# Splitting the row maxima by their upper halves, and moving the last additions to GpSimd, in a cross-attention and mixture-of-experts kernel

## The chip, the cores and the metric

The kernel runs on one core of one Trainium2 chip. The metric is the device time of one execution in microseconds. Three runs of the kernel before gave 481.38, 478.58 and 481.82 us (median 481.38). Another execution was taken by the hardware profiler; it took 478.88 us.

## The reference

The work is one layer of a small model over x and ctx, both 32 x 128 x 128 in f32.

```
x   = x + attention(layernorm(x), ctx, ctx)          # 16 heads of 8, softmax(Q K^T / sqrt 8) V, then Wo
xf  = layernorm(x) as 4096 rows of 128
top_logits, top_idx = top_k(xf @ w_g.T, 2)           # 8 experts
probs = softmax(top_logits)
rank  = place of a row among the rows of its expert (all first choices, then all second ones)
valid = rank < 1280
h   = relu(rows of each expert @ c_fc) ** 2
y   = h @ c_proj
out = x + sum over the two choices of probs * valid * y
```

The softmax subtracts the maximum of each row of scores before the exponential. The kernel does so by a matmul that adds the negative maximum to the scores in PSUM. It needs the maximum to full precision but uses bf16 operands, so it splits the maximum into three bf16 parts whose sum is the f32 number.

## The kernel before, in words

The program has three stages.

**Attention, some 40 to 290 us.** A block is one of 32 sequences of 128 rows. A written schedule (`steps`, j from -2 to 35) works on several blocks at once; each engine has its own `step(j)`, a fixed order of pieces that wait on semaphores. In step j:

- TensorE computes scores for the maxima of block j+2 in four chunks (L1278), the scores for the exponential of block j (L1292) with the maxima added (L1293), the product with V (L1305), and small pieces of blocks j-1 to j-3: the context turned back and forth (L1314, L1319), the output rows (L1325), the normed rows turned (L1338) and the logits (L1343). Between its second and third chunks of scores it turns the split maxima of block j+1 (`maxima_turned`, L1332).
- VectorE (DVE) takes the maxima (L972) and splits them (`negative_max`, L1042, L1045, L1049, L1052). The split has four operations: the negative maximum as bf16, the rest in f32, the rest as bf16, and the last rest as bf16. It also adds the residual (L1018), takes its statistics (L1026, L1033), and makes the normed rows (L1061) and the top choices (L1001, L1007).
- ScalarE (ACT) does the exponentials (L744) and copies the turned maxima out of PSUM into `nT` (L754). The logits of TensorE wait for that copy, as they share bank 7. Before that copy it keeps the normed rows (L766), and in some steps stages a group's rows (L784) or casts a projection (L721).
- GpSimd (POOL) makes inverse deviations (L593, L596), the third parts of K and Q (L522, L527), adds a bias (L516), computes slots of a group, and issues the scatter of rows to the experts' slots (L646).

**Experts, some 308 to 449 us.** 40 chunks of 256 rows, TensorE back to back.

**The end, 456 to 477 us.** SyncE reads the scattered results in eight groups of 512 KB (L474). Each group holds, for four blocks, the result of the first choice and of the second. ACT multiplies the first choice by its probability (L881). DVE multiplies the second choice by its probability and adds it to `xr`, one block at a time (`scalar_tensor_tensor`, L1198), and then adds the weighted first choices of all four blocks in one operation (L1202). SyncE then stores the group (L477, 256 KB).

The arrays at the change are `mxt` (maxima, f32), `nrem` (rest, f32), `nparts_pad` (three bf16 parts in 48 of 128 columns), `pick` (a constant 0/1 selection that multiplies the parts), `xr` (the residual), and `ya` (the groups read back, lying in `v_all` and `rows`).

Of the kernel before, what the change touches and what calls it, by code (L numbers as in the profile page):

```python
# [35 lines left out]
P = 128  # L36
# [26 lines left out]
def xattn_moe_kernel(nc, x, ctx, Wq, bq, Wk, bk, Wv, bv, Wo, bo, w_g, c_fc, c_proj, out):  # L63
# [38 lines left out]
    with ExitStack() as es:  # L102
# [52 lines left out]
        va = [sb(f"va{i}", [P, H, VW]) for i in range(2)]  # L155
        mxt = [sb(f"mxt{i}", [P, H]) for i in range(2)]
        nrem = sb("nrem", [P, H])
        nparts_pad = sb("nparts_pad", [P, P], BF16)
        nparts = nparts_pad[:, 0:3 * H].rearrange("p (t h) -> p t h", t=3)
        nT = [sb(f"nT{i}", [KC, S], BF16) for i in range(4)]  # L160
# [59 lines left out]
        def part_of_room2(n):  # L220
# [13 lines left out]
            xbo xT_ps cT_ps xT_out cT_out q_ps k_ps v_ps q1 k1 qr_done kr_done q2 k2 q3 k3 v_out q_put k_put  # L234
            s1 mx n1 nr n2 n3 nT_ps nT_out nT_clear pick_made s2 ex av va_in av_out nat rec cn_done cnT_ps cnT_out wo_ps
            x1_done st_done mv_done vare_done rstd_done xs_done x1_kept xs_kept xsT_ps xsT_out lg top_done
# [66 lines left out]
        def live(b):  # L303
            return 0 <= b.base < B
# [178 lines left out]
        def _(pool):  # L483
# [63 lines left out]
            for part in range(3):  # L547
                pool.wait_ge(s["pick_made"], part)
                pool.affine_select(out=pick[:], in_=pick[:], compare_op=ALU.not_equal, fill=1.0, base=-H * part,
                                   pattern=[[-1, H], [0, S]], channel_multiplier=1).then_inc(s["pick_made"], 1)  # L550
# [141 lines left out]

            chunks(pool, scatter, 2)


# [190 lines left out]
        def _(dve):  # L886
# [78 lines left out]
            def maxes(b, c):  # L965
                if not live(b):
                    return
                dve.wait_ge(s["s1"], b.times(4, c + 1))
                if c == 0:

                    need(dve, s["nr"], b.times(1, -1))
                dve.tensor_reduce(mxt[b.base % 2][:, HC * c:HC * c + HC],  # L972
                                  bank[c % 2][:].rearrange("p (h k) -> p h k", h=HC), AX.X, ALU.max
                                  ).then_inc(s["mx"], 1)
# [59 lines left out]

            def negative_max(b, part):

                if not live(b):
                    return
                if part == 0:
                    need(dve, s["nT_ps"], b.times(1))  # L1040
                    dve.wait_ge(s["mx"], b.times(4, 4))
                    dve.tensor_scalar(nparts[:, 0, :], mxt[b.base % 2][:], -1.0, None, ALU.mult).then_inc(s["n1"], 1)  # L1042
                if part == 1:
                    dve.wait_ge(s["n1"], b.times(1, 1))
                    dve.scalar_tensor_tensor(out=nrem[:], in0=mxt[b.base % 2][:], scalar=-1.0, in1=nparts[:, 0, :],  # L1045
                                             op0=ALU.mult, op1=ALU.subtract).then_inc(s["nr"], 1)
                if part == 2:
                    dve.wait_ge(s["nr"], b.times(1, 1))
                    dve.tensor_copy(nparts[:, 1, :], nrem[:]).then_inc(s["n2"], 1)  # L1049
                if part == 3:  # L1050
                    dve.wait_ge(s["n2"], b.times(1, 1))
                    dve.tensor_tensor(nparts[:, 2, :], nrem[:], nparts[:, 1, :], ALU.subtract).then_inc(s["n3"], 1)  # L1052

# [36 lines left out]
            def step(j):  # L1090
                g, u, before_g = projecting(j)
                q = counted(j)
                ahead, last, second, third = j + 2, j + (-1), j + (-2), j + (-3)
                negative_max(j + 1, 0)
                maxes(ahead, 0)
                negative_max(j + 1, 1)
                residual(second)
                negative_max(j + 1, 2)
                if q is not None:
                    one_hot_group(q)  # L1100
                negative_max(j + 1, 3)
                residual_statistics(second)
# [90 lines left out]
            for g in range(NG):  # L1193
                y = ya[g]
                dve.wait_ge(ya_in[g], 16)
                for t in range(G):
                    b = G * g + t
                    dve.scalar_tensor_tensor(out=xr[:, b, :], in0=y[:, 1, t, :], scalar=prob[:, 1, b:b + 1],  # L1198
                                             in1=xr[:, b, :], op0=ALU.mult, op1=ALU.add).then_inc(s["added"], 1)
                dve.wait_ge(s["added"], G * (g + 1))  # L1200
                dve.wait_ge(s["weighted"], G * (g + 1))
                dve.tensor_tensor(xr[:, G * g:G * (g + 1), :], xr[:, G * g:G * (g + 1), :], y[:, 0], ALU.add  # L1202
                                  ).then_inc(s["summed"], 1)


        @block.tensor
        def _(pe):
# [119 lines left out]
            def maxima_turned(b):  # L1327
                pe.wait_ge(s["n3"], b.times(1, 1))
                if b.base < 4:
                    need(pe, s["nT_out"], b.base)  # L1330
                need(pe, s["xsT_out"], b.times(1, -3))
                pe.transpose(bank[7][:, 0:S // 2].bitcast(BF16), nparts_pad[:], identb[:]).then_inc(s["nT_ps"], 1)  # L1332

# [151 lines left out]
```

## Time and profile before

| | |
|---|---|
| median of three runs | 481.38 us |
| lowest, highest | 478.58, 481.82 us |
| profiled execution | 478.88 us |
| its span, first to last instruction | 477.1 us |
| busy: TensorE, DVE, ACT, POOL | 369.1, 295.6, 247.3, 252.8 us |
| mean granted TensorE clock | 0.92 |

Times in the rows are in microseconds from the start of the span, durations marked as mean are in nanoseconds. PE is TensorE's matmul, PEld its weight load. `[0.21 <-DVE x]` behind a row says that the engine was idle for 0.21 us before it and what ended that. Matmuls are pipelined: a row's duration is longer than the distance to the next one.

### The profile page before, as it was taken

The page shows a single profiled execution, that of the slowest core. Times are in us where ns is not written, and L with a number is a line of the kernel's source. Part 1 is how long each engine was busy: PE and PEld are TensorE (multiplying, and loading weights), DVE is VectorE, ACT ScalarE, POOL GpSimd, SP SyncE. Part 2 cuts the span into 40 slices and gives each one's busy share as a digit, 9 for nine tenths or more (in the row PEclk, how much of TensorE's full clock was granted, in tenths as well). Part 3 has the DMA queues.
Part 4 walks back from the last instruction along what each step waited for, and adds up shares of the span by engine and source line. Part 5 has one row for each costly group of instructions (what it writes and reads, how often), then busy time and mean ns, then how long its engine had stood idle before and what let it go on. Part 6 is the DMA issues. An engine that isn't in the chain of part 4 may idle for free. (4 is left out here: it accounts for less than half of the span.)

```text
span 477.1 us, 12698 instructions
## 1 busy us (share of the span) xinstructions
PE 369.1 (77%) x4281; PEld 321.0 (67%) x4281; DVE 295.6 (62%) x888; ACT 247.3 (52%) x652; POOL 252.8 (53%) x426
## 2 busy tenths in 40 slices
PE   2453799999999998989988920099999999999700
PEld 1332577787877776777766610099999999999700
DVE  6741778888879788787856320054555564655547
ACT  2112066776677677666646521045565555655344
POOL 3826323241676767676547677415555565555610
PEclk9999999999999999999979755579999999999965
DMA  5979969998773959758720101233424333341168
GB/s 147 355 203 191 283 215 292 268 258 182 153 163 110 214 124 189 157 100 197 159 78 30 38 28 34 64 105 101 136 74 121 102 88 107 95 122 47 33 256 273
DMA packets 80262, 70.29 MB, mean 147 GB/s; under 512 B 6365, under 2 KB 68071, under 8 KB 80208
## 3 DMA queue, kind: packets, MB, share of 16 engines
q1 hardware_dynamic: 75600, 61.20, 51.9%
q0 software_dynamic: 4608, 8.40, 5.6%
q8 instruction: 30, 0.49, 0.4%
q14 instruction: 24, 0.20, 0.1%
HBM read 31.50 MB, written 39.26 MB: 148 GB/s over the span
## 5 line engine op out<-in xcount | busy, mean ns | idle before, releaser
L688 POOL DMA_INDIRECT result_d<-rows x80 | 77.7, 971 | 71.6 <-ACT rows L870 43.9
L972 DVE TENSOR_REDUCE mxt<-bank 128x4 f32<-128x512 f32 x128 | 87.1, 683 | 24.3 <-PE bank L1278 23.1
L744 ACT ACTIVATE pr<-bank 128x512 f32<-128x512 f32 x128 | 76.2, 597 | 34.2 <-PE bank L1293 33.8
L1456 PE MATMUL bank<-w,v_all 128*128 128x128 f32 x640 | 77.7, 275 | 0.0
L1456 PEld LDWEIGHTS bank<-w,v_all 128*128 128x128 f32 x640 | 74.7, 192 | 0.0
L646 POOL DMA_INDIRECT slots_d<-stage,slotig x64 | 64.7, 1011 | 17.9 <-issue 17.9
L1292 PE MATMUL bank<-qs,ks 96*128 96x128 bf16 x512 | 70.7, 224 | 1.1 <-issue 1.1
L1293 PE MATMUL bank<-nT,pick 96*128 96x128 bf16 x512 | 70.5, 223 | 0.0
L1166 DVE SCALAR_TENSOR_TENSOR v_all<-bank,v_all 128x512 f32<-128x512 f32 x80 | 54.6, 690 | 21.8 <-ACT v_all L862 20.8
L862 ACT ACTIVATE v_all<-bank 128x512 f32<-128x512 f32 x80 | 47.8, 597 | 17.2 <-PE bank L1422 12.9
L1292 PEld LDWEIGHTS bank<-qs,ks 96*128 96x128 bf16 x512 | 55.0, 108 | 0.2 <-ACT pr L744 0.2
L1278 PE MATMUL bank<-ks,qs 96*128 96x128 bf16 x512 | 52.0, 229 | 3.7 <-DVE mxt L972 2.0
L1293 PEld LDWEIGHTS bank<-nT,pick 96*128 96x128 bf16 x512 | 51.3, 100 | 1.9 <-issue 1.3
L1158 DVE TENSOR_TENSOR bTl<-bank,bTh 128x256 fp32r<-128x256 f32 x40 | 17.0, 425 | 54.9 <-ACT bTh L856 52.0
L1420 PE MATMUL bank<-bTh,w1h 128*128 128x256 f32 x160 | 49.4, 309 | 0.0
L1421 PE MATMUL bank<-bTh,w1l 128*128 128x256 f32 x160 | 45.9, 287 | 0.0
L1422 PE MATMUL bank<-bTl,w1h 128*128 128x256 f32 x160 | 45.8, 286 | 0.0
L1278 PEld LDWEIGHTS bank<-ks,qs 96*128 96x128 bf16 x512 | 37.4, 102 | 12.2 <-issue 11.1
L1305 PE MATMUL bank<-pr,va 128*32 128x128 f32 x1024 | 44.5, 289 | 0.2
L593 POOL TENSOR_SCALAR vare<-mv 128x1 f32<-128x1 f32 x32 | 7.4, 230 | 64.7 <-DVE mv L1033 64.5
L870 ACT COPY rows<-bank 128x256 f32<-128x256 f32 x40 | 14.9, 372 | 44.1 <-PE bank L1456 44.1
L1430 PE MATMUL bank<-ident,rows 128*128 128x128 f32 x80 | 16.1, 285 | 25.4 <-DMA rows<-slots_d 25.4
(150 smaller groups left out, 741.4 us busy)
## 6 DMA issues: line engine op xcount, KB each, us to landing
slots_d<-empty SPq DMA_DIRECT2D x40, 264.0 KB, 6.8
qs<-q_stack_d SPq DMA_DIRECT2D x16, 384.0 KB, 6.1
ks<-k_stack_d SPq DMA_DIRECT2D x16, 384.0 KB, 7.6
rows<-slots_d SPq DMA_DIRECT2D x40, 132.0 KB, 2.8
result_d<-zeros SPq DMA_DIRECT2D x8, 512.0 KB, 8.3
k_stack_d<-kp SPq DMA_DIRECT2D x8, 384.0 KB
q_stack_d<-qp SPq DMA_DIRECT2D x8, 384.0 KB
w<-in_L_ffn_c_fc SPq DMA_DIRECT2D x9, 256.0 KB
```

Of the source, the lines that this page charges most:

```text
L646: pool.indirect_dma_start(slots_d, bass.IndirectOffsetOnAxis(ap=slotig[:, t, k:k + 1], axis=0), stage[:, k, t, :], None, bounds_check=E * ...
L688: pool.indirect_dma_start(result_d, bass.IndirectOffsetOnAxis(ap=br[v % (2 * NCH)][:, t, D:D + 1].bitcast(I32), axis=0), ys[v % NCH][:, t, ...
L744: act.activation(pr[c][:], bank[2 + c % 2][:], ACT.Exp, scale=SCALE).then_inc(s["ex"], 1)
L862: act.activation(hr[v % 2][:, half * HB:(half + 1) * HB], bank[2 + 2 * (v % 2) + half][:], ACT.Relu).then_inc(s["hr_done"], 1)
L972: dve.tensor_reduce(mxt[b.base % 2][:, HC * c:HC * c + HC], bank[c % 2][:].rearrange("p (h k) -> p h k", h=HC), AX.X, ALU.max).then_inc(s[ ...
L1166: dve.scalar_tensor_tensor(out=sq[v % 2][:, cols], in0=bank[2 + 2 * (v % 2) + half][:], scalar=0.0, in1=hr[v % 2][:, cols], op0=ALU.max, o ...
L1278: mm = pe.matmul(bank[c % 2][:, h * S:(h + 1) * S], q_[:, cols], k_[:, cols], start=True, stop=True)
L1292: pe.matmul(to, k_[:, cols], q_[:, cols], start=True, stop=False)
L1293: mm = pe.matmul(to, pick[:, head, :], nT[b.base % 4][:], start=False, stop=True)
L1420: pe.matmul(out_, wh, bh, start=first, stop=False)
L1421: pe.matmul(out_, wl, bh, start=False, stop=False)
L1456: mm = pe.matmul(bank[6 + i][:, t * D:(t + 1) * D], sq[i][:, f * CH + t * P:f * CH + (t + 1) * P], w2[w][:, f * D:(f + 1) * D], start=f == ...
```

## The change

The maxima and their rests now lie in one f32 tile `mr` (128 columns, two buffers): columns 0 to 15 the maxima, 16 to 31 the first rest, 32 to 47 the second. The three bf16 parts are no longer written: `high` is a view of the upper 16 bits of each f32 word, every second bf16 of the tile. Each rest is what is left when the upper half of the word before is subtracted. So the split takes two operations (`first_rest`, `second_rest`) in place of four. The sign goes into the constant `pick`, filled with -1 in place of 1. TensorE turns the strided view `high`. At the end, the eight additions of the weighted first choices go from DVE to POOL, behind its last scatter.

```diff
-        mxt = [sb(f"mxt{i}", [P, H]) for i in range(2)]
-        nrem = sb("nrem", [P, H])
-        nparts_pad = sb("nparts_pad", [P, P], BF16)
-        nparts = nparts_pad[:, 0:3 * H].rearrange("p (t h) -> p t h", t=3)
+        mr = [sb(f"mr{i}", [P, P]) for i in range(2)]
+        high = [m[:].bitcast(BF16).rearrange("p (n two) -> p n two", two=2)[:, :, 1] for m in mr]
...
-                pool.affine_select(out=pick[:], in_=pick[:], compare_op=ALU.not_equal, fill=1.0, base=-H * part,
+                pool.affine_select(out=pick[:], in_=pick[:], compare_op=ALU.not_equal, fill=-1.0, base=-H * part,
...
             chunks(pool, scatter, 2)
+
+            for g in range(NG):
+                own = xr[:, G * g:G * (g + 1), :]
+                pool.wait_ge(s["weighted"], G * (g + 1))
+                pool.wait_ge(s["added"], G * (g + 1))
+                pool.tensor_tensor(own, own, ya[g][:, 0], ALU.add).then_inc(s["summed"], 1)
...
-                    need(dve, s["nr"], b.times(1, -1))
-                dve.tensor_reduce(mxt[b.base % 2][:, HC * c:HC * c + HC],
+                    need(dve, s["nT_ps"], b.times(1, -1))
+                dve.tensor_reduce(mr[b.base % 2][:, HC * c:HC * c + HC],
...
-            def negative_max(b, part):
...
-                if part == 0:
-                    need(dve, s["nT_ps"], b.times(1))
-                    dve.wait_ge(s["mx"], b.times(4, 4))
-                    dve.tensor_scalar(nparts[:, 0, :], mxt[b.base % 2][:], -1.0, None, ALU.mult).then_inc(s["n1"], 1)
-                if part == 1:
-                    dve.wait_ge(s["n1"], b.times(1, 1))
-                    dve.scalar_tensor_tensor(out=nrem[:], in0=mxt[b.base % 2][:], scalar=-1.0, in1=nparts[:, 0, :],
-                                             op0=ALU.mult, op1=ALU.subtract).then_inc(s["nr"], 1)
-                if part == 2:
-                    dve.wait_ge(s["nr"], b.times(1, 1))
-                    dve.tensor_copy(nparts[:, 1, :], nrem[:]).then_inc(s["n2"], 1)
-                if part == 3:
-                    dve.wait_ge(s["n2"], b.times(1, 1))
-                    dve.tensor_tensor(nparts[:, 2, :], nrem[:], nparts[:, 1, :], ALU.subtract).then_inc(s["n3"], 1)
+            def first_rest(b):
...
+                dve.wait_ge(s["mx"], b.times(4, 4))
+                dve.tensor_tensor(mr[i][:, H:2 * H], mr[i][:, 0:H], high[i][:, 0:H], ALU.subtract).then_inc(s["r1"], 1)
+
+            def second_rest(b):
...
+                dve.wait_ge(s["r1"], b.times(1, 1))
+                dve.tensor_tensor(mr[i][:, 2 * H:3 * H], mr[i][:, H:2 * H], high[i][:, H:2 * H], ALU.subtract
+                                  ).then_inc(s["r2"], 1)
...
-                negative_max(j + 1, 0)
+                first_rest(j + 1)
                 maxes(ahead, 0)
-                negative_max(j + 1, 1)
+                second_rest(j + 1)
                 residual(second)
-                negative_max(j + 1, 2)
                 if q is not None:
                     one_hot_group(q)
-                negative_max(j + 1, 3)
                 residual_statistics(second)
...
-                dve.wait_ge(s["added"], G * (g + 1))
-                dve.wait_ge(s["weighted"], G * (g + 1))
-                dve.tensor_tensor(xr[:, G * g:G * (g + 1), :], xr[:, G * g:G * (g + 1), :], y[:, 0], ALU.add
-                                  ).then_inc(s["summed"], 1)
...
-                pe.wait_ge(s["n3"], b.times(1, 1))
+                pe.wait_ge(s["r2"], b.times(1, 1))
...
-                pe.transpose(bank[7][:, 0:S // 2].bitcast(BF16), nparts_pad[:], identb[:]).then_inc(s["nT_ps"], 1)
+                pe.transpose(bank[7][:, 0:S // 2].bitcast(BF16), high[b.base % 2], identb[:]).then_inc(s["nT_ps"], 1)
```

DVE's order within one attention step, before. The row of `mxt<-bank` is a chunk's maxima, the next rows are the split of the block before it with the residual between.

```order
L1042 TENSOR_SCALAR nparts_pad<-mxt 128x16 [waits mx,nT_ps]
L972 TENSOR_REDUCE mxt<-bank 128x4 [waits nr,s1]
L1045 SCALAR_TENSOR_TENSOR nrem<-mxt,nparts_pad 128x16 [waits n1]
L1018 TENSOR_TENSOR x_1<-bank,xr 128x128 [waits xs_done,x1_kept,wo_ps]
L1049 CAST nparts_pad<-nrem 128x16 [waits nr]
L1052 TENSOR_TENSOR nparts_pad<-nrem,nparts_pad 128x16 [waits n2]
L1026 BN_STATS st<-x_1 128x6 [waits mv_done,x1_done]
```

The same place of the changed program (line numbers are its own):

```order
L1044 TENSOR_TENSOR mr<-mr 128x16 [waits mx]
L975 TENSOR_REDUCE mr<-bank 128x4 [waits nT_ps,s1]
L1052 TENSOR_TENSOR mr<-mr 128x16 [waits r1]
L1021 TENSOR_TENSOR x_1<-bank,xr 128x128 [waits xs_done,x1_kept,wo_ps]
L1029 BN_STATS st<-x_1 128x6 [waits mv_done,x1_done]
```

The last part of the split now stands where the second operation stood, ahead of the residual; two operations between the residual and its statistics are gone.

DVE's last rows, before: the end's last two groups.

```order
L1198 SCALAR_TENSOR_TENSOR xr<-rows,prob,xr 128x128 [waits ya_in6]
L1198 SCALAR_TENSOR_TENSOR xr<-rows,prob,xr 128x128 x3
L1202 TENSOR_TENSOR xr<-xr,rows 128x512 [waits weighted,added]
L1198 SCALAR_TENSOR_TENSOR xr<-rows,prob,xr 128x128 [waits ya_in7]
L1198 SCALAR_TENSOR_TENSOR xr<-rows,prob,xr 128x128 x3
L1202 TENSOR_TENSOR xr<-xr,rows 128x512 [waits weighted,added]
```

and POOL's last rows of the changed program, which before ended with its last scatter:

```order
L686 DMA result_d<-rows 8192x128 [waits y_out]
L686 DMA result_d<-rows 8192x128
L697 TENSOR_TENSOR xr<-xr,v_all 128x512 [waits added,weighted] x4
L697 TENSOR_TENSOR xr<-xr,rows 128x512 [waits added,weighted] x4
```

The additions stand behind POOL's last scatter of results, and DVE's multiplications of a group no longer wait for the addition of the group before.

## Rows read from the trace of the kernel before

**Rows 1.** The chain of waits that ended last: start, us, what; its end.

```profile
456.94 5.35 DMA v_all<-result_d
...
473.60 0.69 DVE xr L1202
```

**Rows 2.** Waits, 60 to 258 us: waiter, releaser, us, times, longest.

```profile
PE bank L1343 <- ACT nT L754: 6.8, 11, 1.0
...
PEld bank L1332 <- DVE nparts_pad L1052: 4.4, 10, 1.1
PEld bank L1338 <- DVE xs L1061: 3.4, 10, 0.5
```

**Rows 3.** Lines: one removed operation; count, busy us, mean ns, idle before.

```profile
L1049 DVE CAST nparts_pad<-nrem 128x16 bf16<-128x16 f32 x32 | 5.3, 167 | 0.1
```

**Rows 4.** Timeline of one step, DVE and TensorE's weight load: start, us, what.

```profile
117.49 0.17 DVE L1045 SCALAR_TENSOR_TENSOR nrem<-mxt,nparts_pad 128x16 f32<-128x16 f32 x1
...
117.57 0.28 DVE L1018 TENSOR_TENSOR x<-bank,xr 128x128 f32<-128x128 f32 x1
...
118.05 0.17 DVE L1052 TENSOR_TENSOR nparts_pad<-nrem,nparts_pad 128x16 bf16<-128x16 f32 x1
118.14 0.28 DVE L1026 BATCH_NORM_STATS2 st<-x 128x6 f32<-128x128 f32 x1
118.27 0.10 PEld L1332 LDWEIGHTS bank<-identb,nparts_pad 128*128 128x128 bf16 x1 [0.21 <-DVE nparts_pad L1052]
```

**Rows 5.** Timeline of a step that stages a group.

```profile
131.36 1.14 ACT L784 COPY stage<-rows 128x512 f32<-128x512 f32 x2
...
132.81 0.36 PE L1343 MATMUL bank<-wgT,xsT 128*128 128x8 f32 x2 [0.72 <-ACT nT L754]
...
133.28 0.75 DVE L928 SCALAR_TENSOR_TENSOR kr<-bank,bk_col,kp 128x512 f32<-128x512 f32 x1 [0.72 <-ACT kp L707]
```

**Rows 6.** Timeline of POOL behind the last blocks.

```profile
268.78 0.22 POOL L593 TENSOR_SCALAR vare<-mv 128x1 f32<-128x1 f32 x1 [1.95 <-DVE mv L1033]
```

**Rows 7.** Timeline of DVE and POOL where they meet.

```profile
64.86 1.15 POOL L522 TENSOR_TENSOR kp<-kr,kp 128x512 bf16<-128x512 f32 x1
...
65.42 0.63 DVE L1045 SCALAR_TENSOR_TENSOR nrem<-mxt,nparts_pad 128x16 f32<-128x16 f32 x1
...
150.04 1.18 POOL L522 TENSOR_TENSOR kp<-kr,kp 128x512 bf16<-128x512 f32 x1
150.04 1.22 DVE L1042 TENSOR_SCALAR nparts_pad<-mxt 128x16 bf16<-128x16 f32 x1
...
151.50 1.05 POOL L508 TENSOR_TENSOR rstdA<-vareA,mhalf 128x4 f32<-128x4 f32 x1
...
151.78 0.16 DVE L1045 SCALAR_TENSOR_TENSOR nrem<-mxt,nparts_pad 128x16 f32<-128x16 f32 x1
```

**Rows 8.** Timeline of the end.

```profile
459.84 1.14 DVE L1198 SCALAR_TENSOR_TENSOR xr<-v_all,prob,xr 128x128 f32<-128x128 f32 x4 [8.57 <-DMA v_all<-result_d]
461.17 0.69 DVE L1202 TENSOR_TENSOR xr<-xr,v_all 128x512 f32<-128x512 f32 x1 [0.19 <-ACT v_all L881]
...
468.88 1.28 ACT L881 ACTIVATE rows<-rows,prob 128x128 f32<-128x128 f32 x4 [0.15 <-DMA rows<-result_d]
...
473.60 0.69 DVE L1202 TENSOR_TENSOR xr<-xr,rows 128x512 f32<-128x512 f32 x1
```

**Rows 9.** Line 516: POOL additions of the same size; ns min/median/max.

```profile
L516 POOL TENSOR_TENSOR xr<-xr,bo_all x8: 1261/1270/1282, 11.2 to 188.7; 128x512 f32<-128x512 f32 x8
```

**Rows 10.** Windows of the end; last columns: clock, DMA share, GB/s.

```profile
472.00:473.00 1.00, 0.00 (x0) 0.00 (x0) 1.00 (x4) 0.00 (x0) 0.00 (x0) 0.50 1.05 314
...
474.00:475.00 1.00, 0.00 (x0) 0.00 (x0) 0.29 (x1) 0.00 (x0) 0.00 (x0) 0.50 0.38 109
```

**Rows 11.** Lines: weight load of a turned f32 tile.

```profile
L1338 PEld LDWEIGHTS bank<-ident,xs 128*128 128x128 f32 x32 | 4.7, 148 | 10.3 <-DVE xs L1061 9.7 <-issue 0.5
```

**Rows 12.** Windows near 240 us; PE busy first, granted clock third from the end.

```profile
240.00:248.00 8.00, 7.08 (x76) 5.70 (x76) 2.94 (x14) 2.30 (x8) 2.82 (x3) 0.57 0.16 50
```

More of the change, by code:

```diff
@@ L234, in xattn_moe_kernel @@
             xbo xT_ps cT_ps xT_out cT_out q_ps k_ps v_ps q1 k1 qr_done kr_done q2 k2 q3 k3 v_out q_put k_put
-            s1 mx n1 nr n2 n3 nT_ps nT_out nT_clear pick_made s2 ex av va_in av_out nat rec cn_done cnT_ps cnT_out wo_ps
+            s1 mx r1 r2 nT_ps nT_out nT_clear pick_made s2 ex av va_in av_out nat rec cn_done cnT_ps cnT_out wo_ps
             x1_done st_done mv_done vare_done rstd_done xs_done x1_kept xs_kept xsT_ps xsT_out lg top_done
@@ L1033, in residual_moments @@
                 dve.bn_aggr(mv[:], st[:]).then_inc(s["mv_done"], 1)
-            def negative_max(b, part):
+            def first_rest(b):
                 if not live(b):
                     return
-                if part == 0:
-                    need(dve, s["nT_ps"], b.times(1))
-                    dve.wait_ge(s["mx"], b.times(4, 4))
-                    dve.tensor_scalar(nparts[:, 0, :], mxt[b.base % 2][:], -1.0, None, ALU.mult).then_inc(s["n1"], 1)
-                if part == 1:
-                    dve.wait_ge(s["n1"], b.times(1, 1))
-                    dve.scalar_tensor_tensor(out=nrem[:], in0=mxt[b.base % 2][:], scalar=-1.0, in1=nparts[:, 0, :],
-                                             op0=ALU.mult, op1=ALU.subtract).then_inc(s["nr"], 1)
-                if part == 2:
-                    dve.wait_ge(s["nr"], b.times(1, 1))
-                    dve.tensor_copy(nparts[:, 1, :], nrem[:]).then_inc(s["n2"], 1)
-                if part == 3:
-                    dve.wait_ge(s["n2"], b.times(1, 1))
-                    dve.tensor_tensor(nparts[:, 2, :], nrem[:], nparts[:, 1, :], ALU.subtract).then_inc(s["n3"], 1)
+                i = b.base % 2
+                dve.wait_ge(s["mx"], b.times(4, 4))
+                dve.tensor_tensor(mr[i][:, H:2 * H], mr[i][:, 0:H], high[i][:, 0:H], ALU.subtract).then_inc(s["r1"], 1)
+            def second_rest(b):
+                if not live(b):
+                    return
+                i = b.base % 2
+                dve.wait_ge(s["r1"], b.times(1, 1))
+                dve.tensor_tensor(mr[i][:, 2 * H:3 * H], mr[i][:, H:2 * H], high[i][:, H:2 * H], ALU.subtract
+                                  ).then_inc(s["r2"], 1)
             def normed(b):
```

## The prediction

> **What bounds the kernel now.** I read the chain of waits first, as its end is the end of the program. It finishes with DVE's last addition of weighted first choices, 473.60 to 474.29, behind a load of 5.35 us [rows 1]; the last store takes the remaining 2.8 us of the 477.1 us span. So the additions that move to POOL lie on the path. In that stage DVE works without a pause: four multiply-adds of a block take 1.14 us, the addition 0.69, and with a small overlap a group takes 1.77 us, eight of them from 459.84 to 474.29 [rows 8]. ACT needs 1.28 us for a group, and the last of the eight loads lands only at 468.88 [rows 8].
>
> For the attention stage I read who waits for whom. TensorE is busy nearly throughout, and what matters are its stops: for the last part of the split maxima 4.4 us in 10 stops, for the copy nT by ACT 6.8 us in 11, for the normed rows of DVE 3.4 us in 10 [rows 2]. The reader is to see there that three different engines end these stops, and that they follow each other within a step, so a stop that goes may come back at the next. The expert stage is untouched.
>
> **The attention stage, part by part.** Two small DVE operations per block go, the cast (mean 167 ns, [rows 3]) and one of the two that made parts; the other two change their form and stay where they were. All of them have 16 columns, where the fixed part rules, so I take the new ones at the old durations. At 32 blocks the removed busy time is 32 x (0.167 + 0.17) = 10.8 us of DVE. DVE is not what bounds the stage; what counts is when things get ready.
>
> - The turned maxima. The second rest now stands where the rest stood, which ended at 117.66; before, TensorE waited for the part that ended at 118.22, and stopped for 0.21 us [rows 4]. So the parts are ready some 0.5 us earlier, and most of the 4.4 us of stops can go.
> - Where that comes back. The logits of the next block wait for ACT's copy of these maxima, and ACT first finishes what its own queue holds: in a step that stages a group, two copies of 1.14 us stand ahead of it and TensorE stops 0.72 us at the logits [rows 5]. A stop that goes in front of that one is given back to it. Such steps, and those with a projection's cast ahead of the copy, are about half.
> - The normed rows. Between the residual and its statistics two operations go, but the statistics read the residual's result, which is there only 0.28 us after 117.57, so they start about 0.2 us earlier and not 0.34 [rows 4]. In steps where DVE then waits for ACT's projection (0.72 us, [rows 5]) even this is lost. In about nine steps TensorE's stop for the normed rows shrinks, by 0.2 us each: 1.5 us of the 3.4.
> - Together: some 0.9 us in the first blocks, where nothing stands behind the stop, 1.2 us in the steps where ACT has nothing ahead of its copy, 1.5 us for the normed rows: 3.3 us with rounding, between nothing and 7.8 (both groups of stops gone, [rows 2]). It reaches the end, because POOL's last scatters begin after a wait of 1.95 us for DVE's statistics [rows 6] and so come earlier with the blocks.
> - The strided view as weights: the load of the contiguous bf16 tile takes 0.10 us [rows 4], that of an f32 tile, which reads as many bytes' width as the strided view spans, 0.148 [rows 11]. 32 x 0.05 = 1.6 us at most, nothing at least; it begins ahead of its matmul, so I take nothing.
>
> **The end.** Without contention POOL would add a group in 1.27 us [rows 9], a little under ACT's 1.28 us, so it would follow ACT. With 0.1 us to take up each group, as DVE needs now (461.07 to 461.17, [rows 8]), its eight additions would end at 461.1 + 8 x 1.37 = 472.1, against 474.29: 2.2 us earlier. The DMA engines leave no more: they are full from 472 to 473 and have room only behind that, 0.38 of 474 to 475 [rows 10].
>
> But the two engines would now work at the same time, both on operands in SBUF. Where they met before, DVE's subtraction of 16 columns (two inputs in SBUF, normally 0.165 us) took 0.63 us: it began at 65.42 and ended at 66.05, when POOL's subtraction of 512 columns had ended at 66.01. A second one, a single-input operation, took 1.22 us beside POOL's 1.18 [rows 7]. Yet beside POOL's power of 4 columns, 1.05 us long, the same DVE subtraction took 0.16 [rows 7]: what blocks is POOL's reading of a long row, not its being busy. The multiply-adds of the end have two inputs in SBUF and the moved additions have 512 columns, so I take it that they exclude each other. Of the blocked 0.165 us all but 0.03 passed before POOL's end, so 0.13 us per turn overlaps. Then: first four multiply-adds 1.13, eight additions at 1.27 = 10.16, seven times (1.13 - 0.13) = 7.0. Last addition: 459.84 + 18.3 = 478.1, 3.8 us later than now. Ends for this: 2.2 us earlier (no exclusion) and 4.7 later (exclusion with no overlap at all, 459.84 + 1.13 + 10.16 + 7 x 1.13 = 479.0).
>
> The Trainium skill, page SBUF — State Buffer, section Who interferes with whom, says that a DVE instruction with two SBUF inputs contends with a GpSimd instruction that reads SBUF, and that the one that comes second is fully blocked. It speaks against this change; by it the sum would be the later end, 4.7 us, and by the row's overlap 3.8. The trace agrees with it in one row of one meeting [rows 7].
>
> **Sum.** -3.3 + 3.8 = +0.5 us on the profiled execution of 478.88, so 479.4. The three runs average 480.6, 1.7 above that execution (their median 2.5 above); with the average's offset I forecast **481 us**, no change. One per cent, 4.8 us, is about what a measurement of this kernel can tell, as its runs lie 3.2 us apart.
>
> **Rivals.**
>
> - No exclusion at the end (the one row of rows 7 is something else, for instance POOL's own short stall). Then 3.3 + 2.2 = 5.5 us less: 475.1. For it: multiply-adds are short and leave gaps. Against: both meetings of rows 7. Chance 0.18.
> - POOL is starved, and it gets slower. DVE's four multiply-adds of a group run without a pause [rows 8]; if none of them lets POOL in between, POOL gets its turn only when DVE waits for a load, so its additions gather behind DVE's last work. DVE ends at 468.88 + 1.13 = 470.0, then up to eight additions of 1.27 plus a gap of 0.06: 480.6, 6.3 us later. If the attention stage gives back nothing beside it, 486.9. It decides from whether POOL's first addition starts before DVE's second group is done. Chance 0.08.
> - The attention stage gives nearly all its stops back to TensorE (7.8 us) beside exclusion: 480.6 - 7.8 + 3.8 = 476.6. Against: rows 5. Chance 0.08.
> - The split does not shorten anything, since each step is paced by ACT's queue: 480.6 + 3.8 = 484.4, within 1%. Chance 0.12, and my forecast holds the remaining 0.54.
>
> **Numbers.** The granted clock can move any case: it fell to 0.57 on the mean of 240 to 248 us [rows 12], after stops of TensorE, and a program with other stops may meet this elsewhere; 2 us either way. The range reaches from the case without exclusion, 475.1 (half of it is left out below 475), to 486.5, the starved case with little gain: **474.8 to 486.5**. Own range of the forecast: 478 to 484. Faster by over 1% (below 476.6): 0.14 of the case without exclusion and 0.04 of the full gain, 0.18. Slower by over 1% (above 486.2): 0.08. Within: 0.74.
>
> **What would show it.** In the changed profile: the additions on POOL take 1.27 us and DVE's multiply-adds in groups of four come to about 2.4 us instead of 1.14, the last addition ends some 18 us after the first load has landed (my exclusion), or 12 us after (rival one), or all additions follow DVE's end in a row (rival two). TensorE's stops for the maxima go from 4.4 us to under 1, its stops for nT grow, those for the normed rows shrink by a third to a half; block to block the steps shorten by 0.1 us on average. I am wrong if POOL's additions and DVE's multiply-adds overlap with neither stretched, or if the last scatter of rows to slots begins no earlier than before.

## The result, and the profile after

| | before | after |
|---|---|---|
| median | 476.34 us (19 runs, 473.44 to 481.82) | 482.57 us (19 runs, 478.73 to 483.77) |
| profiled execution, its span | 478.88, 477.1 us | 482.18, 480.4 us |
| mean granted clock of the profile | 0.920 | 0.921 |

The ratio of the times is 1.0126, with an interval from 1.0105 to 1.0148: the change makes the kernel slower by 6.0 us. The forecast was no change, at 481 us. The time of 482.57 lies near it only because the forecast was laid on a high basis: the three runs shown before averaged 480.6, and over 19 runs the kernel before takes 476.34. That is luck. In the forecast's own terms, the sum said +0.5 us and the chip said +6.0.

The chain of waits of the changed kernel ends in a place that the prediction had not looked at (start, us, what):

```profile
456.33 1.14 DVE xr L1197 x4
457.48 9.95 DVE xr L1197 x18
467.69 4.43 DVE xr L1197 x9
472.23 1.29 POOLq L102
```

Before, the chain ended with DVE's last addition [rows 1]; here its last piece is POOL's sequencer at L102, which is the program's closing barrier. What each engine does there stands in the rows of that line (duration in ns, minimum, median, maximum; start in us):

```profile
L102 DVEq DRAIN  x1: 6047/6047/6047, 466.1 to 466.1; - x1
L102 POOLq DRAIN  x1: 7920/7920/7920, 472.2 to 472.2; - x1
...
L102 SPq DRAIN  x1: 13/13/13, 476.1 to 476.1; - x1
L102 SPq EVENT_SEMAPHORE  x1: 17/17/17, 480.3 to 480.3; - x1
```

A drain is the closing instruction of an engine, behind which it reports itself done. SyncE has seen the last store land and is through its drain at 476.1. It then does nothing until 480.3, because POOL's drain, issued while its last addition starts, goes on for 7.92 us. The waits of SyncE from 440 us on say the same (waiter, releaser, us, times, longest):

```profile
SPq L475 <- POOL xr L697: 14.3, 8, 2.5
SPq L102 <- PEq L102: 4.3, 1, 4.3
```

and in the kernel before:

```profile
SPq L102 <- PEq L102: 0.2, 1, 0.2
```

The engine named as releaser is only the last in the barrier's order; PE had been done since 447. The one that was late is POOL. Its last addition of 1.26 us starts at 472.25 and ends at 473.51, so its drain ends 6.6 us after its last work. Before, the drain had the same tail, but in another place:

```profile
L102 POOLq DRAIN  x1: 9335/9335/9335, 452.2 to 452.2; - x1
...
L102 SPq DRAIN  x1: 13/13/13, 476.9 to 476.9; - x1
```

POOL's last scatter ran from 453.91 to 454.88 there, and the drain ended at 461.5, again 6.6 us later, beside the loads and the additions. It cost nothing, because POOL had no work in the end stage. The change gives it some.

The additions themselves (timeline of POOL):

```profile
457.64 1.31 POOL L697 TENSOR_TENSOR xr<-xr,v_all 128x512 f32<-128x512 f32 x1 [6.37 <-ACT v_all L885]
459.77 1.26 POOL L697 TENSOR_TENSOR xr<-xr,v_all 128x512 f32<-128x512 f32 x1 [0.82 <-ACT v_all L885]
461.85 1.26 POOL L697 TENSOR_TENSOR xr<-xr,v_all 128x512 f32<-128x512 f32 x1 [0.82 <-DVE xr L1197]
...
472.25 1.26 POOL L697 TENSOR_TENSOR xr<-xr,rows 128x512 f32<-128x512 f32 x1 [0.82 <-DVE xr L1197]
```

and DVE's multiply-adds (all 16 of each half; ns, minimum, median, maximum):

```profile
L1197 DVE SCALAR_TENSOR_TENSOR xr<-v_all,prob,xr x16: 339/342/1371, 456.3 to 463.5; 128x128 f32<-128x128 f32 x16
L1197 DVE SCALAR_TENSOR_TENSOR xr<-rows,prob,xr x16: 337/340/1373, 463.7 to 471.8; 128x128 f32<-128x128 f32 x16
```

POOL takes an addition every 2.08 us with 0.82 idle between, and in each group but the first, one multiply-add in four takes 1.37 us in place of 0.34: it begins just behind the start of POOL's addition and ends 0.14 us after that addition's end. The two engines take turns. A group costs 2.08 us, where DVE alone took 1.77 [rows 8]. The 0.82 between POOL's additions are the last 0.14 of the blocked multiply-add, two more of them until 0.68, and 0.14 until POOL has taken up the finished group; in these DVE begins the next group's first.

So from the first multiply-add to the end of the span: before 459.84 to 477.1, 17.3 us; after 456.33 to 480.4, 24.1 us. Of the 6.8 us more, 2.7 are the turns (17.2 us to the last addition in place of 14.45), and 4.1 are the drain: the span ends 6.9 us behind the last addition, not 2.8.

In the attention stage the waits of TensorE from 60 to 258 us now read:

```profile
PE bank L1338 <- ACT nT L758: 9.3, 14, 2.2
PE bank L1314 <- DVE cn L993: 3.3, 5, 1.1
...
PEld bank L1314 <- DVE cn L993: 4.6, 5, 1.4
PEld bank L1333 <- DVE xs L1062: 4.1, 11, 0.7
...
PEld bank L1327 <- DVE mr L1052: 0.8, 2, 0.4
```

The stops for the maxima fell from 4.4 us to 0.8, those for nT grew from 6.8 to 9.3, those for the normed rows did not shrink (3.4 before, [rows 2]), and those for the normed context (`cn`) grew from 1.6 us in 5 stops of the weight load to 4.6 in 5.

### The profile page after: what moved, and what is told of

Its sections match the earlier page's. It is cut to its first block and busy times, and to the rows that moved or that the text cites. A ratio compares the mean times of both kernels' runs of the same rounds, so it can differ in the third digit from the quotient of the medians.

```text
span 480.4 us, 12603 instructions
## 1 busy us (share of the span) xinstructions
PE 362.4 (75%) x4281; PEld 318.5 (66%) x4281; DVE 291.5 (61%) x816; ACT 248.0 (52%) x652; POOL 263.0 (55%) x434
## 5 line engine op out<-in xcount | busy, mean ns | idle before, releaser
L975 DVE TENSOR_REDUCE mr<-bank 128x4 f32<-128x512 f32 x128 | 87.2, 683 | 26.2 <-PE bank L1273 24.8
L1288 PE MATMUL bank<-nT,pick 96*128 96x128 bf16 x512 | 69.2, 221 | 0.6 <-issue 0.6
L1287 PE MATMUL bank<-qs,ks 96*128 96x128 bf16 x512 | 69.2, 221 | 0.0
L1300 PE MATMUL bank<-pr,va 128*32 128x128 f32 x1024 | 43.1, 282 | 0.2
```

Of the source, the lines that this page charges most:

```text
L975: dve.tensor_reduce(mr[b.base % 2][:, HC * c:HC * c + HC], bank[c % 2][:].rearrange("p (h k) -> p h k", h=HC), AX.X, ALU.max).then_inc(s[" ...
L1287: pe.matmul(to, k_[:, cols], q_[:, cols], start=True, stop=False)
L1288: mm = pe.matmul(to, pick[:, head, :], nT[b.base % 4][:], start=False, stop=True)
```

## Experiments

Ratios are against runs of the kernel before on the same chip, with a 95% interval; 0.01 is 4.8 us. The differences in us are worked out from the ratios, which aren't quite the quotients of the medians (for e1 that would be 0.992). The kernel before had a median of 477.1 us beside e1 to e4, 477.3 beside e5 to e8 and 476.4 beside e9 to e11, so experiments of different groups are compared by their ratios.

### The two halves apart

**e1_split**: the changed kernel with the additions left on DVE.

```diff
-            for g in range(NG):
-                own = xr[:, G * g:G * (g + 1), :]
-                ...
-                pool.tensor_tensor(own, own, ya[g][:, 0], ALU.add).then_inc(s["summed"], 1)
...
+                dve.wait_ge(s["added"], G * (g + 1))
+                dve.wait_ge(s["weighted"], G * (g + 1))
+                dve.tensor_tensor(xr[:, G * g:G * (g + 1), :], xr[:, G * g:G * (g + 1), :], y[:, 0], ALU.add
+                                  ).then_inc(s["summed"], 1)
```

> Only the new split of the maxima; the last additions stay on DVE. Theory A (the end costs all of the loss, as the profiles show 24.1 us from the first landed load to the end of the span where before had 17.3, and the attention stage gives nearly nothing): 6.8 of the measured 6.0 us belong to the end, so this kernel is 0.8 us faster than before, ratio 0.998. Theory B (the prediction's attention gain was right): 3.3 us faster, ratio 0.993. Rival C (the new split costs time, since its two-input subtractions on SBUF meet GpSimd): slower by 1 us or more.

Measured: 473.3 us, ratio 0.9937 [0.9908, 0.9966], 3.0 us faster. The split is a gain, of the size that the forecast had given it; whether for its reasons is asked further down.

**e2_end**: the kernel before with only the additions moved to POOL (the lines above, taken from DVE and put on POOL).

> Only the move of the last additions to GpSimd; the old split stays. Theory A: slower than before by 6.8 us, ratio 1.014. Of this, 2.7 us lie ahead of the last addition (GpSimd and DVE exclude each other, a group takes 2.08 us) and 4.1 us behind it (GpSimd's closing drain of 6.6 us ends behind the last store). Theory B: since the attention stage would have hidden 3.3 us, 9.3 us slower, ratio 1.019.

Measured: 482.77 us, ratio 1.014 [1.0093, 1.0187], 6.7 us slower. The last addition ends at 472.96 and the span at 479.8, with SyncE waiting 4.3 us at the barrier again. The whole loss is in the end. The two halves sum to +3.7 us where the change gave +6.0; the intervals of the three ratios together allow that difference, and it stays without a cause.

### The drain

**e3_small_last**: the kernel before; POOL gets one more instruction, of 0.1 us, that waits for the last addition.

```diff
             chunks(pool, scatter, 2)
+            pool.wait_ge(s["summed"], NG)
+            pool.memset(mhalf[:], -0.5).then_inc(s["rt"], 1)
```

> The kernel before with one small GpSimd instruction (a memset of 128x4) that waits for the last addition of DVE. Theory drain (GpSimd's closing drain always takes 6.6 us from its last work, hidden before since that work ended 22 us ahead of the end): the span ends 0.2 + 6.6 + 0.2 = 7.0 us behind the last addition instead of 2.8, so 4.1 us slower, ratio 1.009. Rival (the drain was long only because of the eight additions of 128x512 or their meeting with DVE): no change, ratio 1.000.

Measured: 481.23 us, ratio 1.0107 [1.0073, 1.0141], 5.1 us slower, for an instruction of 0.1 us on which nothing depends. Its place, the drain's and SyncE's wait (timeline; line of the barrier; waits):

```profile
472.33 0.10 POOL L696 MEMSET mhalf<- 128x4 f32 x1 [19.35 <-DVE xr L1205]
```

```profile
L102 POOLq DRAIN  x1: 6753/6753/6753, 472.3 to 472.3; - x1
L102 SPq COMPARE_BRANCH  x1: 38/38/38, 474.7 to 474.7; - x1
```

```profile
SPq L102 <- PEq L102: 4.4, 1, 4.4
```

DVE's end stage is that of the kernel before, and there is no addition on POOL, so exclusion has no part in it. SyncE's wait for the drain is 4.4 us here, in the same place. Nor does the size of the work matter: the drain outlasts the last work by 6.6 us whether that was a scatter, an addition of 1.26 us or a memset of 0.10.

### Exclusion

**e4_psum**: the changed kernel, with the multiply-adds' first input in PSUM. Its output leaves the second choices out; it is there for its time alone.

```diff
-                    dve.scalar_tensor_tensor(out=xr[:, b, :], in0=y[:, 1, t, :], scalar=prob[:, 1, b:b + 1],
+                    dve.scalar_tensor_tensor(out=xr[:, b, :], in0=bank[t][:, 0:D], scalar=prob[:, 1, b:b + 1],
```

> The changed kernel, but DVE's multiply-adds of the end read their first input from PSUM banks 0 to 3 instead of the loaded second choices, so the output leaves those out; they have one input in SBUF. Theory exclusion through two SBUF inputs: DVE and GpSimd run side by side, a group takes GpSimd about 1.3 us instead of 2.08, the last addition ends some 12.3 us behind the first landing instead of 17.2, and the kernel is 4.9 us faster than the changed one, 1 us slower than before (the drain stays): ratio 1.002. Rival (GpSimd's 2.08 us cadence has another cause, such as hand-over of semaphores, 0.8 us each): a group stays at 2.08 us, ratio 1.013.

Measured: 476.78 us, ratio 0.9997 [0.9966, 1.0028]. The additions follow ACT, the multiply-adds are not stretched, and all three engines work at once (timeline):

```profile
465.73 1.26 POOL L697 TENSOR_TENSOR xr<-xr,rows 128x512 f32<-128x512 f32 x1
465.81 1.28 ACT L885 ACTIVATE rows<-rows,prob 128x128 f32<-128x128 f32 x4 [0.16 <-DMA rows<-result_d]
465.81 1.12 DVE L1197 SCALAR_TENSOR_TENSOR xr<-bank,prob,xr 128x128 f32<-128x128 f32 x4 [0.32 <-DMA rows<-result_d]
```

Four multiply-adds take 1.12 us beside an addition of 1.26. The last addition ends 11.8 us after the first multiply-add, not 17.2. With one of this operation's tensors out of SBUF there is no exclusion; with both in SBUF there is. The drain still ends the program here, 6.6 us after the last addition:

```profile
L102 POOLq DRAIN  x1: 7933/7933/7933, 467.1 to 467.1; - x1
```

By its own rows, this kernel's end (first multiply-add to end of span, 18.6 us) is 1.4 us longer than before although its last addition comes 2.7 us sooner. So even without any exclusion the end would have become no shorter.

**e5_first_half**: the changed kernel with only groups 0 to 3 added by POOL, 4 to 7 by DVE.

```diff
-            for g in range(NG):
+            for g in range(NG // 2):
...
+                if g >= NG // 2:
+                    dve.wait_ge(s["summed"], g)
+                    ...
+                    dve.tensor_tensor(xr[:, G * g:G * (g + 1), :], xr[:, G * g:G * (g + 1), :], y[:, 0], ALU.add
```

> The changed kernel, but GpSimd adds only groups 0 to 3 and DVE groups 4 to 7, as before the change. Theory (exclusion and closing drain are separate costs): GpSimd's last addition ends some 9 us behind the first landing and its drain 6.6 us later, ahead of the last store, so the drain costs nothing; four groups at 2.08 us and four at 1.77 put the last addition 15.5 us behind the first landing, 1.1 us later than all on DVE. Against the kernel with only the split (ratio 0.994) 1.1 us slower: ratio 0.996. Rival (the first half costs as much as the whole, by something at the hand-over): ratio 1.005 or more.

Measured: 476.49 us, ratio 0.9971 [0.9937, 1.0006]. POOL's drain starts at 466.1 and takes 7.93 us, so it ends at 474.0, before the last addition at 474.3, and is hidden. What is left is half of the exclusion: 15.8 us from the first multiply-add to the last addition, 1.4 more than before and 1.4 less than with all eight (some 0.2 of it is that DVE's own groups take 1.83 us there and not 1.77). Two kernels, one with the drain and no exclusion, one with half the exclusion and no drain, so separate the two costs of 2.7 and 4.1 us. These sizes are read from the rows; the ratios, with intervals of 0.003 to each side, confirm that neither kernel is as slow as the changed one, and no more.

### Where the split's three microseconds come from

DVE's small operations are fewer, and the last part is ready earlier. Each can be put back without the other.

**e7_rest_late**: e1 with the second rest behind the residual and the one-hot group, where the last part was made before.

```diff
-                second_rest(j + 1)
                 residual(second)
                 if q is not None:
                     one_hot_group(q)
+                second_rest(j + 1)
```

> The split alone, but the second rest stands behind the residual and the one-hot operations, where the last part stood before the change: two DVE operations fewer, but TensorE waits nearly as long for the maxima as before. If the gain of the split (3.0 us) is that the parts are ready earlier: half of it or less is left, ratio 0.997 or more. If it is DVE's shorter chain: the gain stays, ratio 0.994. If it is neither but the lucky place of clock falls: anywhere from 0.993 to 1.000 with block 0 to block 23 taking 154 to 155 us, as in all six profiles so far.

Measured: 473.85 us, ratio 0.9923 [0.9895, 0.9952].

**e8_spare_ops**: e1 with a cast and a subtraction of 16 columns into a tile that nothing reads, at the places of the two that went.

```diff
                 residual(second)
...
+                dve.tensor_copy(spare[:, 0:H], mr[...][:, H:2 * H]).then_inc(s["sp1"], 1)
                 if q is not None:
                     one_hot_group(q)
...
+                dve.tensor_tensor(spare[:, H:2 * H], mr[...][:, H:2 * H], spare[:, 0:H], ALU.subtract
+                                  ).then_inc(s["sp2"], 1)
```

> The split alone, with a cast and a subtraction of 16 columns into a spare tile put back where the old split had them: the parts are ready as early as with the split, but DVE's chain is as long as before. If the gain is in the earlier parts: it stays, ratio 0.994. If it is in DVE's shorter chain: ratio 0.998 to 1.000; TensorE's stops for the normed rows and the context then grow over the split alone.

Measured: 474.14 us, ratio 0.9929 [0.9895, 0.9963]. With either half taken away the gain stays.

**e9_late_and_spare**: both at once, so that DVE's chain is as long, and each part as late, as before; the views, the sign in the constant and the double buffer remain.

```diff
-                second_rest(j + 1)
...
+                    dve.tensor_tensor(spare[:, H:2 * H], mr[...][:, H:2 * H],
+                                      mr[...][:, 0:H], ALU.subtract).then_inc(s["sp2"], 1)
                 residual(second)
...
+                    dve.tensor_copy(spare[:, 0:H], mr[...][:, H:2 * H]).then_inc(s["sp1"], 1)
                 if q is not None:
                     one_hot_group(q)
...
+                second_rest(j + 1)
```

> The split with the adds left on DVE, but with the second rest at the place that it had before, and with two operations of DVE of the same size as the cast and the subtraction that the split drops, into a spare tile: DVE's chain of a step is as long as before and each part of the maxima as late. If the split's 3 us come from DVE reaching the maxima earlier, and one half of that is enough, taking both halves away gives the time before: ratio 0.998 to 1.0, and TensorE's weight loads for turned maxima wait again, about 4 us over 10 in the 60 to 236 us stretch. Rival: the gain isn't in that time at all (it is in the dropped wait of the second rest for the cast tile, or in less half-clock time): ratio 0.993, with those stops back all the same.

Measured: 476.24 us against 476.42, ratio 0.9985 [0.9951, 1.0019]. The gain is gone, as far as whole runs can tell it: by their ratios e9 and e1 are 2.3 us apart, and their intervals overlap by 0.0015. The stops for the turned maxima are back, as they were (waits, 60 to 236 us):

```profile
PEld bank L1336 <- DVE mr L1047: 4.9, 11, 1.1
```

So the gain needs one of the two halves, and either seems enough. The distances between the context rows on DVE (`cn<-bank,rden`, one row for each of the 32 blocks) say more. Between blocks 17 and 21 lie, in the kernel before, 27.05 us:

```profile
182.10 0.29 DVE L990 TENSOR_TENSOR cn<-bank,rden 128x128 f32<-128x128 f32 x1
...
209.15 0.29 DVE L990 TENSOR_TENSOR cn<-bank,rden 128x128 f32<-128x128 f32 x1
```

and in the changed kernel 26.55:

```profile
181.88 0.28 DVE L993 TENSOR_TENSOR cn<-bank,rden 128x128 f32<-128x128 f32 x1
...
208.43 0.29 DVE L993 TENSOR_TENSOR cn<-bank,rden 128x128 f32<-128x128 f32 x1
```

Read the same way, in us:

| blocks | before | after | e1 | e7 (shorter chain) | e8 (earlier rest) | e9 (neither) |
|---|---|---|---|---|---|---|
| 17 to 21 | 27.05 | 26.55 | 26.53 | 26.45 | 26.86 | 27.05 |
| 9 to 25 | 106.5 | 104.7 | 104.6 | 104.4 | 105.8 | 106.5 |
| 0 to 9 | 59.3 | 61.4 | 60.7 | 61.0 | 58.5 | 59.2 |
| 0 to 25 | 165.7 | 166.0 | 165.4 | 165.4 | 164.2 | 165.7 |

In blocks 9 to 25 the pace comes from DVE's shorter chain: e7, which has it, gains 2.1 us, e8, which has only the earlier rest, 0.7, and e9, with neither, nothing. But the kernels with the shorter chain lose most of this in the blocks before, and from block 0 to block 25 e1 is only 0.4 us ahead of the kernel before, and e8 1.5.

The rows show what the first blocks lose. The norm of the next group of blocks, four operations of DVE, ran beside POOL's subtraction of 512 columns without meeting it in the kernel before. It began 0.91 us ahead of it (timeline, DVE and POOL):

```profile
72.71 1.03 DVE L915 TENSOR_SCALAR xnA<-xr,mvA,rstdA 128x128 f32<-128x128 f32 x4
...
73.62 1.15 POOL L527 TENSOR_TENSOR qp<-qr,qp 128x512 bf16<-128x512 f32 x1
```

With the shorter chain it begins only 0.65 us ahead, and one of its four operations takes 1.20 us in place of 0.34 (e1):

```profile
72.23 1.88 DVE L913 TENSOR_SCALAR xnA<-xr,mvA,rstdA 128x128 f32<-128x128 f32 x4
...
72.88 1.15 POOL L525 TENSOR_TENSOR qp<-qr,qp 128x512 bf16<-128x512 f32 x1
```

From block 0's context to block 1's it is 7.21 us in e1 where it was 6.35, and the 0.86 more is what that operation lost. The same happens in two more of the five groups, at 98.8 and 125.7 us, and so in every kernel with the shorter chain; it happens in none of before, e2, e3, e8 and e9. That e8 gains as much as e1 in whole runs fits with it. The context stands behind the norm on DVE, and TensorE's stops for it in these steps grow from 0.51, 0.20 and 0.20 us to 1.37, 1.02 and 1.01. So the change brought a second exclusion, in a stage where nothing had been moved.

**e6_copy_first**: e1 with ACT's copy of the turned maxima ahead of its copies of the normed rows, of the group's rows and of the projection.

```diff
                 exps(j, 0)
+                maxima_out(j + 1)
                 keep_normed(j + (-3))
...
-                maxima_out(j + 1)
```

> The split alone, and ScalarE copies the turned maxima out ahead of keeping the normed rows, staging a group and casting a projection. Theory (TensorE's stops moved from the maxima to the logits, which wait for this copy, 7.5 us in 12 stops of the split-only profile): those stops go, the copy waits for TensorE instead, and the kernel is 2 to 5 us faster than with the split alone: ratio 0.985 to 0.99. Rival (the stops move on to the normed rows and the context, which DVE ends, or ScalarE now idles at the copy and its exponentials come later): no change against the split alone, ratio 0.994, or slower.

Measured: 476.1 us, ratio 0.9982 [0.9947, 1.0018]. The stops for nT are gone from TensorE's waits, and the time is not: it stops at the product with V instead (waits, 60 to 236 us; 5.5 us in 17 stops in e1):

```profile
PEld bank L1298 <- ACT pr L742: 12.4, 29, 1.3
```

ACT's queue holds the same work in another order, and its exponentials are now what is late. This is the way in which a stop comes back that the forecast had named, one step further on, and it costs the split's gain.

**e10_context_first** and **e11_late_context_first**: e1 and e7 with DVE's context ahead of the four operations of the next norm.

```diff
                 sums(last)
+                normal_context(last)
                 if u == 0 and g is not None:
                     norm(g)
-                normal_context(last)
```

> The split with the adds left on DVE, and in the steps in which both stand together the context's normalizing is given to DVE ahead of the four operations of the next step's norm. The stops of TensorE for the context (4.6 us over 5 and 3.3 over 5) should go. If they are TensorE's loss, 3 to 5 us come back: ratio 0.983 to 0.988 against the kernel before. Rival: the norm's normed rows are then late by the time of the context's operations, and the stops for them and for nT take the gain: ratio 0.993 as the split alone.

> As e10, with the second rest at its old late place. If the order of DVE's two norms is what costs, ratio 0.983 to 0.988; if the stops only change their name, ratio 0.992 to 0.994 as with the late rest alone.

Measured: 480.81 us, ratio 1.0083 [1.0043, 1.0122], and 479.47 us, ratio 1.0069 [1.0039, 1.0099]. Both expectations fell: the stops for the context are gone, and yet each is 7 us worse than its own base. The rows show one reason. In e1, in the last two of the five groups, the norm's four operations take 1.02 us and end just when POOL's subtraction of 512 columns begins (timeline, DVE and POOL):

```profile
181.13 1.02 DVE L913 TENSOR_SCALAR xnA<-xr,mvA,rstdA 128x128 f32<-128x128 f32 x4
...
182.10 1.15 POOL L525 TENSOR_TENSOR qp<-qr,qp 128x512 bf16<-128x512 f32 x1
```

In e10 they start only 0.23 us ahead of it, not 0.97, and meet it:

```profile
185.10 1.98 DVE L913 TENSOR_SCALAR xnA<-xr,mvA,rstdA 128x128 f32<-128x128 f32 x4 [0.17 <-issue]
...
185.33 1.15 POOL L525 TENSOR_TENSOR qp<-qr,qp 128x512 bf16<-128x512 f32 x1
```

One of the four takes 1.2 us, now in all five groups, where e1 had this in the first three. TensorE's stops for the normed rows grow from 3.4 us in 10 to (waits, 60 to 236 us)

```profile
PEld bank L1331 <- DVE xs L1056: 10.1, 10, 2.1
```

Between blocks 9 and 21 a group of four takes 28.4 to 30.6 us there, in e1 26.5 to 27.3, 7.9 us more in all. The two meetings that are new give 0.9 us each by themselves. That the rest follows behind them, or comes from the new order as such, was not measured.

The best kernels of all are e1, e7 and e8, which whole runs can't tell apart: 3 to 4 us faster than the kernel before, 9 to 10 faster than the changed one.

## Why the prediction was wrong, point by point

- **What bounds the kernel.** The chain was read rightly up to DVE's last addition. The step that failed is the sentence behind it, "the last store takes the remaining 2.8 us of the span". That is a reading of the kernel before, and it was carried over as if it would hold after, where 6.9 us lie behind the last addition. The program ends when every engine is through its closing drain, and POOL's is the long one: 6.6 us after its last work. In the kernel before it ended at 461.5, hidden by 15 us. The sum has no term for it: the chain shows only what came last, and the row that names the drain is a line of the barrier, not one of the kernel's work. Missing term: +4.1 us (SyncE's wait for it is 4.3 us, in e3 4.4, where it had been 0.2).
- **Exclusion.** Right in kind (e4, e5), at the end of the program. Its size was 2.7 us and not 3.8. The mis-sized term is "0.13 us per turn overlaps", taken from one blocked operation of 16 columns [rows 7]. With 128 columns, 0.20 of the blocked operation's 0.34 us passes before POOL ends, and POOL starts 0.12 before DVE's last one ends: 0.31 per turn. So a turn costs 0.82 and not 1.0 us, and 1.3 + 8 x 1.26 + 7 x 0.82 = 17.1, where 18.3 was forecast and 17.2 measured. The Trainium skill's rule (page SBUF — State Buffer, section Who interferes with whom), by which the second of the two is fully blocked, holds here in each of the seven turns, but for that overlap.
- **The attention stage.** The size was right, -3.0 for -3.3 us, and that is luck for the most part, as the steps to it came true only in part. Right: the stops for the maxima went from 4.4 us to 0.8, and those for nT grew. Wrong: "TensorE's stop for the normed rows shrinks", which was to be 1.5 us of the gain; those stops are 4.1 us in 11 where they had been 3.4 in 10 (and 3.4 in 10 in e1). Wrong too: "some 0.9 us in the first blocks"; from block 0 to block 9 e1 takes 1.5 us more and not less. Not foreseen: the norm that meets POOL's subtraction there, though the prediction had such meetings before it in [rows 7], and with it the stops for the context, 1.6 us before and 4.6 after, 2.5 of the 3.0 us more in the three steps with a meeting. The steps "shorten by 0.1 us on average" from block 9 to 25 (0.12), but over blocks 0 to 25 by 0.02 in e1, and not at all in the changed kernel. The last scatter of rows to slots does begin earlier, at 300.0 us where it was 304.6, but in e2, with the old split, it begins at 301.1, so that sign tells little.
- **The strided weights.** The load takes 100 ns in the mean, where the contiguous one had 97: nothing, as taken.
- **The basis.** "The average's offset", 1.7 us above the profiled execution, came from three runs. Of 90 runs of the kernel before, the median is 476.9, so the three were high. This moved the forecast time and not its sign, but it hid the size of the miss.
- **The rivals.** The one that ended slower was POOL being starved, at 486.9. It didn't happen: the additions were not starved, POOL's first ran beside DVE's second group, and they took turns. The rival that was wanted, a cost that sits behind the last addition, was not among them. The case without exclusion, at 475.1 near the lower end of the range, lacked the same term: e4 is that case, and it gains nothing (ratio 0.9997).

What stays open is where the split's 3.0 us lie. From block 0 to block 25 the profiles show 0.4 of them. Behind it one profile of each can't place them, since the granted clock moves that stretch more than the split does (windows from block 24's context to block 31's; the granted clock is the third number from the end), in the kernel before and in e2, whose attention stage is the same:

```profile
227.38:273.79 46.41, 40.90 (x576) 31.90 (x573) 26.88 (x112) 27.49 (x85) 28.81 (x65) 0.85 0.30 75
```

```profile
228.08:269.76 41.68, 36.96 (x576) 28.68 (x573) 26.91 (x111) 27.58 (x85) 28.53 (x64) 0.96 0.33 84
```

In e1 the stretch takes 42.1 us, also at 0.96: no gain over e2. Over whole runs part of the gain may be the clock. The time that a run spends at half clock (an estimate: twice its span times what its mean granted clock lacks to 1) goes with its length, 0.34 us for each us in 90 runs of the kernel before (correlation 0.84; the clock is known to 0.001, which is 1 us of that time). The median of that time is 69.6 us there and 67.4 in e1, which makes 0.7 us. At a like granted clock of 0.930 the kernel before has a median of 475.0 us in eight runs and e1 473.3 in three, so some gain remains at equal clock. No run shows its place.

## What to carry to other kernels

Before moving work to an engine that had none at the end of the program, read the closing barrier's rows in the trace of before: when each engine's drain ends, and how long after its last work. An engine whose drain has a tail should have had its last instruction by that much before the end. And before shifting a DVE operation by a few tenths, look at which long reads POOL does in the same microsecond: 0.13 to 0.26 us less between two operations cost 0.86 us here, three times, in a stretch where the change was to help.

## What the runs showed of the hardware

- GpSimd's closing drain ends 6.6 us after its last work, whatever that was: a scatter (before), an addition of 512 columns (after, e2, e4, e5) or a memset of 4 columns (e3). The drains of ACT and DVE are issued beside their last work too, and end within 0.1 us of it: ACT's last work ends at 470.16 and DVE's at 474.29 (before):

```profile
L102 ACTq DRAIN  x1: 1302/1302/1302, 468.9 to 468.9; - x1
L102 DVEq DRAIN  x1: 730/730/730, 473.6 to 473.6; - x1
```

- Exclusion between DVE and POOL also caught an operation with a single tensor as input: the norm's tensor by two per-partition scalars, 128 columns in f32, took 1.2 us in place of 0.34 beside POOL's subtraction of 512 columns. Of those with two inputs it caught DVE's first rest of 16 columns in e1 (1.12 us at 178.06, beside POOL's 1.17 at 177.97). With the first input in PSUM, no multiply-add was stretched (e4).
